# Keys of two batches placed later, one-hots of group 0 bunched, and sums of block 0 begun ahead of the main loop

### What is the reference?

```python
# x: 3125 x 256, 53125 edges src -> dst, sorted by dst
z = layernorm(x)
h = z @ w_gnn + b_gnn
agg = segment_sum(h[src], dst, 3125)
deg = maximum(segment_sum(1, dst, 3125), 1)
x = x + agg / deg
xt = layernorm(x)            # 3125 steps of one recurrent cell
xi, xg, xo = xt @ U_i + b_i, xt @ U_c + b_c, xt @ U_o + b_o
def step(h, c):              # V_i, V_c, V_o: 256 x 256
    i, o = sigmoid(xi_t + h @ V_i), sigmoid(xo_t + h @ V_o)
    g = tanh(xg_t + h @ V_c)
    c = h * c + i * g
    h = o * tanh(c)
out = x + all h
```

### Which lines change?

Keys of batches 3 and 4 are no longer placed at line 15 and turned at line 18: VectorE places them at place 92 of the main loop, and TensorE turns and ScalarE copies them at place 98. Their tiles move into `c_st`, the state of the recurrence, which GpSimd therefore clears at its turn 3 instead of before the main loop. One-hots of group 0 come three groups per line instead of two, and the counts two lines after them instead of three. From line 18 on, VectorE computes all low parts (before, it had the odd ones from 9 on), so that TensorE's subtracting matmul and ScalarE's copy fall away there. Twenty of the twenty-five sum steps of block 0 are done by TensorE at j = 26 of the front loop, into bank 7 instead of bank 0, and left out of places 4 to 23.

```diff
         c_st = sb("c_st", [P, RUN + 1, HH, CHUNKS])
+        before_c = c_st[:, :, :, :].rearrange("p a m k -> p (a m k)")
+        LATE_KEYS = (3, 5)
+        late_n = (LATE_KEYS[1] - LATE_KEYS[0]) * WIN_EDGES
+        late_win = before_c[0:WIN_ROWS, 0:2 * late_n].bitcast(I32).rearrange("p (b e a) -> p b e a", a=2, e=WIN_EDGES)
+        late_edges = before_c[:, 2 * late_n:4 * late_n]
+        late_chunk, late_key = (late_edges[0:WIN_ROWS, a * late_n:(a + 1) * late_n].rearrange(
+            "p (b e) -> p b e", e=WIN_EDGES) for a in range(2))
+        col_thr = before_c[0:WIN_ROWS, 4 * late_n:4 * late_n + WIN_BATCHES]
         line = h_flat[0:NB, 0:BLOCKS * LINE // 2].bitcast(F16).rearrange("p (j f) -> p j f", f=LINE)
...
         ps_sum = [bank[0], bank[1]]
+        EARLY_SUMS = 20
+
+        def sum_bank(turn):
+
+            return bank[7] if turn == 0 else ps_sum[turn % 2]
         ps_zT = bank[5]
...
         ps_one = bank[5]
-        KEY_ROUNDS = [(0, 1), (1, 3), (3, 5)]
+        KEY_ROUNDS = [(0, 1), (1, 3), LATE_KEYS]
+
+        def edges_of(n):
+
+            b0, b1 = KEY_ROUNDS[n]
+            if KEY_ROUNDS[n] == LATE_KEYS:
+                return late_win, late_chunk, late_key
+            return win_edges[:, b0:b1, :, :], edge_chunk[:, b0:b1, :], edge_key[:, b0:b1, :]
+
+        def edge_columns(a, b):
+
+            if b < LATE_KEYS[0]:
+                at_a = (a * WIN_BATCHES + b) * WIN_EDGES
+                return edges_p[:, at_a:at_a + WIN_EDGES]
+            at_a = a * late_n + (b - LATE_KEYS[0]) * WIN_EDGES
+            return late_edges[:, at_a:at_a + WIN_EDGES]
+
+        PLACE_LATE_KEYS, TURN_LATE_KEYS = 92, 98
         def edges_at(a, b):
...
         def low_by_dve(t):
-            return t >= 9 and t % 2 == 1
+            return t >= 9 and t % 2 == 1 or t >= 18
         def lows_dve(t):
...
             return t + 1 - lows_dve(t)
-        PLACE_KEYS, TURN_KEYS = (4, 8, 15), (6, 11, 18)
-        HOTS_FROM, HOTS_LATER = 7, 3
+        PLACE_KEYS, TURN_KEYS = (4, 8), (6, 11)
+        HOTS_FROM, HOTS_LATER = 7, 2
         WARM_FIRST, WARM_EACH = 14, 1
...
         def first_hots(j):
-            return range(max(0, 2 * (j - HOTS_FROM)), min(max(0, 2 * (j - HOTS_FROM + 1)), OUTS))
+            return range(min(max(0, 3 * (j - HOTS_FROM)), OUTS), min(max(0, 3 * (j - HOTS_FROM + 1)), OUTS))
         def first_counts(j):
...
             pool.wait_ge(before_ready, ROW_PARTS)
+            nc.gpsimd.memset(late_edges[96:P, :], -1.0).then_inc(late_pads, 1)
             nc.gpsimd.memset(edges_p[96:P, :], -1.0).then_inc(later_set, 1)
...
                 pool.wait_ge(starts_known, 1 + [b < b1 for b0, b1 in KEY_ROUNDS].index(True))
+                to = win_edges[:, b, :, :] if b < LATE_KEYS[0] else late_win[:, b - LATE_KEYS[0], :, :]
                 pool.indirect_dma_start(
-                    win_edges[:, b, :, :].rearrange("p e a -> p (e a)"), None, dst_src,
+                    to.rearrange("p e a -> p (e a)"), None, dst_src,
                     bass.IndirectOffsetOnAxis(ap=start_i[:, b:b + 1].bitcast(U32), axis=0),
...
                 halve(gb[:, n, :], 0.5)
-            nc.gpsimd.memset(c_st[:, :, :, :], 0.0).then_inc(e_start, 1)
             nc.gpsimd.memset(h16[:, 0, :, :], 0.0).then_inc(e_start, 1)
-            pool.wait_ge(edges_ps, len(KEY_ROUNDS))
+            pool.wait_ge(edges_ps, len(TURN_KEYS))
+            for b in range(*LATE_KEYS):
+                pool.wait_ge(win_edges_in[b], 16)
             pool.wait_ge(line_ps, BLOCKS)
...
             for turn in range(BLOCKS - 1):
+                if turn == 3:
+                    pool.wait_ge(edges_ps, len(KEY_ROUNDS))
+                    nc.gpsimd.memset(c_st[:, :, :, :], 0.0).then_inc(e_start, 1)
                 if turn >= 3:
...
                     act.wait_ge(sum_ps, RUN * (g - 1))
+                if i == HOT_WINDOWS - 1 and g == 1:
+                    for b in range(*LATE_KEYS):
+                        act.wait_ge(win_edges_in[b], 16)
                 n0, n = i - last, last + 1
...
                     counts_out(w + WINDOWS)
+                if w == TURN_LATE_KEYS:
+                    copy_keys(len(TURN_KEYS))
                 if w == 97:
...
                     pe.wait_ge(keys_ready, b0)
+                if KEY_ROUNDS[n] == LATE_KEYS:
+                    pe.wait_ge(late_pads, 1)
                 for b in range(b0, b1):
                     for a in (PART, KEY):
-                        at_a = (a * WIN_BATCHES + b) * WIN_EDGES
-                        mm = nc.tensor.transpose(edges_at(a, b), edges_p[:, at_a:at_a + WIN_EDGES], ident[:, :])
+                        mm = nc.tensor.transpose(edges_at(a, b), edge_columns(a, b), ident[:, :])
                 mm.then_inc(edges_ps, 1)
...
                                  start=True, stop=True).then_inc(count_ps, 1)
+
+            def sums(turn, s):
+                of = counts[turn // RUN % 2][:, turn % RUN, s, :]
+                nc.tensor.matmul(sum_bank(turn)[:, 0:D + 1], of, line[:, s, D:2 * D + 1],
+                                 start=(s == 0), stop=False, skip_group_check=True)
+                return nc.tensor.matmul(sum_bank(turn)[:, 0:D], of, line[:, s, 0:D],
+                                        start=False, stop=(s == BLOCKS - 1), skip_group_check=True)
             for j in range(BLOCKS + 3):
...
                     keep_busy(WARM_EACH)
-
-            def sums(turn, s):
-                of = counts[turn // RUN % 2][:, turn % RUN, s, :]
-                nc.tensor.matmul(ps_sum[turn % 2][:, 0:D + 1], of, line[:, s, D:2 * D + 1],
-                                 start=(s == 0), stop=False, skip_group_check=True)
-                return nc.tensor.matmul(ps_sum[turn % 2][:, 0:D], of, line[:, s, 0:D],
-                                        start=False, stop=(s == BLOCKS - 1), skip_group_check=True)
+                if j == BLOCKS + 1:
+                    pe.wait_ge(counted, OUTS)
+                    pe.wait_ge(keys_ready, KEY_ROUNDS[len(TURN_KEYS) - 1][1])
+                    pe.wait_ge(later_set, LATER)
+                    pe.wait_ge(line_low_act, lows_act(EARLY_SUMS - 1))
+                    pe.wait_ge(line_low_dve, lows_dve(EARLY_SUMS - 1))
+                    for s in range(EARLY_SUMS):
+                        sums(0, s)
             def turn_z2(t):
...
                     spread_tops(1, 3, ps_zT, 2)
+                if w == TURN_LATE_KEYS:
+                    turn_keys(len(TURN_KEYS))
                 if w == 104:
+                    pe.wait_ge(keys_ready, WIN_BATCHES)
                     pe.wait_ge(uv_hi, 6)
...
                 t, s = divmod(w - SUM_AFTER, BLOCKS)
-                if 0 <= t < BLOCKS:
+                if 0 <= t < BLOCKS and (t > 0 or s >= EARLY_SUMS):
+                    if t == 0 and s == EARLY_SUMS:
+                        pe.wait_ge(line_low_act, lows_act(BLOCKS - 1))
+                        pe.wait_ge(line_low_dve, lows_dve(BLOCKS - 1))
                     if s == 0:
...
                             pe.wait_ge(pads_set, 1)
-                        if t == 0:
-                            pe.wait_ge(later_set, LATER)
-                            pe.wait_ge(line_low_act, lows_act(BLOCKS - 1))
-                            pe.wait_ge(line_low_dve, lows_dve(BLOCKS - 1))
                         if t >= 2:
...
                     dve.wait_ge(win_edges_in[b], 16)
-                of_src, of_dst = win_edges[:, b0:b1, :, 1], win_edges[:, b0:b1, :, 0]
-                chunk, key = edge_chunk[:, b0:b1, :], edge_key[:, b0:b1, :]
+                win, chunk, key = edges_of(n)
+                of_src = win[:, :, :, 1]
                 link(nc.vector.tensor_scalar(chunk, of_src, 1.0 / STEPS, -(STEPS - 1) / (2.0 * STEPS), ALU.mult, ALU.add))
...
                     counted_op(nc.vector.scalar_tensor_tensor(
-                        out=edge_key[:, b, :], in0=win_edges[:, b, :, 0], scalar=col_thr[:, b:b + 1],
-                        in1=edge_chunk[:, b, :], op0=ALU.subtract, op1=ALU.subtract))
+                        out=key[:, b - b0, :], in0=win[:, b - b0, :, 0], scalar=col_thr[:, b:b + 1],
+                        in1=chunk[:, b - b0, :], op0=ALU.subtract, op1=ALU.subtract))
                 settle()
...
                             52: lambda: x_scales(),
+                            PLACE_LATE_KEYS: lambda: edge_places(len(PLACE_KEYS)),
                             145: count_covered}
```

More of the change, by code:

```diff
@@ L131, in bass_gnn_lstm_kernel @@
             "p (b e a) -> p b e a", b=WIN_BATCHES, a=2)
-        col_thr = early(WIN_ROWS, WIN_BATCHES)
         row_thr = early(P, NW)
@@ L264, in bass_gnn_lstm_kernel @@
         edges_ps = sem("edges_ps")
+        late_pads = sem("late_pads")
         keys_ready = sem("keys_ready")
@@ L1713, in finish @@
                 dve.wait_ge(sum_ps, turn + 1)
-                number = ps_sum[turn % 2][0:NB, D:D + 1]
+                number = sum_bank(turn)[0:NB, D:D + 1]
```

(2 more changed lines are left out.)

### Where does the old version spend its time?

One profiled execution on the slowest core, in us unless ns is written; L12 is line 12 of the kernel. 1 busy time (PEld: TensorE's weight loads), 2 busy tenths in 40 slices (PEclk: granted clock), 3 DMA queues, 4 the chain that ended last, 5 costly groups with the idle time before them and its releaser, 6 DMA issues.

```text
span 462.3 us, 15480 instructions
## 1 busy us (share of the span) xinstructions
PE 414.3 (90%) x6096; PEld 364.7 (79%) x6096; DVE 349.8 (76%) x1119; ACT 321.5 (70%) x905; POOL 186.5 (40%) x322
## 2 busy tenths in 40 slices
PE   3886988979999999999999999999788889999992
PEld 2574777868898999989898898888777778888882
DVE  4979986987897778786786834536577778888884
ACT  1675787466865767677775864564788888888881
POOL 6740750355456454574554533323122222322220
PEclk9899799999999999999999999999999999999996
DMA  7364001331000001000100000000100000110112
GB/s 191 69 147 136 2 1 33 104 103 45 33 25 3 1 1 56 4 1 1 58 1 3 1 22 35 1 3 6 53 3 4 4 4 4 59 37 26 60 58 63
DMA packets 9604, 16.91 MB, mean 37 GB/s; under 512 B 2006, under 2 KB 7451, under 8 KB 9526
## 3 DMA queue, kind: packets, MB, share of 16 engines
q1 hardware_dynamic: 8230, 14.60, 10.5%
q0 software_dynamic: 880, 0.86, 0.9%
q10 hardware_dynamic: 416, 0.39, 0.3%
HBM read 6.23 MB, written 9.61 MB: 34 GB/s over the span
## 4 chain that ended last, share of the span: by engine, by line
PE 39%; DVE 34%; ACT 12%; issue 7%; POOL 5%; DMA 2%; SPq 0%; DVEq 0%; ACTq 0%
PE bank L1251 10%; PE bank L1253 9%; PE bank L1285 9%; DVE hots L1641 6%; ACT tc L1067 6%; DVE h L1862 5%; DVE h L1899 5%; PE bank L1203 4%; DVE c_st L1857 4%; PE bank L1313 4%; POOL newton L763 2%; DMA x_sb<-in_x_dram 2%; POOL rstd L764 2%; ACT counts L904 2%; DVE h_flat L1862 1%
## 5 line engine op out<-in xcount | busy, mean ns | idle before, releaser
L1203 PE MATMUL bank<-hots 128*128 128x125 f16 x625 | 120.9, 223 | 1.5 <-ACT counts L904 1.5
L1641 DVE TENSOR_TENSOR hots<-iota,kp 128x1024 f16<-128x1024 f16 x160 | 108.6, 709 | 8.3 <-PE bank L1203 7.8
L1391 PE MATMUL bank<-h,V 128*128 128x62 f16 (+1 forms) x2952 | 100.8, 192 | 13.2 <-DVE h L1862 8.6
L1391 PEld LDWEIGHTS bank<-h,V 128*128 128x128 f16 x2952 | 92.8, 97 | 24.4 <-issue 23.0
L1251 PE MATMUL bank<-h_flat,counts 125*128 125x257 f16 x375 | 97.0, 273 | 0.4 <-ACT h_flat L892 0.4
L1253 PE MATMUL bank<-h_flat,counts 125*128 125x256 f16 x375 | 96.1, 271 | 0.0
L797 POOL TENSOR_TENSOR hc<-h_flat,c_st 128x126 f32<-128x126 f32 x80 | 34.0, 425 | 95.1 <-DVE c_st L1857 85.0
L904 ACT ACTIVATE counts<-bank 125x500 f16<-125x500 f32 x96 | 55.6, 614 | 21.2 <-PE bank L1203 20.2
L1251 PE MATMUL bank<-h_flat,gx 125*128 125x257 f16 x250 | 68.2, 273 | 0.0
L1253 PE MATMUL bank<-h_flat,gx 125*128 125x256 f16 x250 | 67.4, 270 | 0.0
L1203 PEld LDWEIGHTS bank<-hots 128*128 128x128 f16 x625 | 57.5, 98 | 9.2 <-DVE hots L1641 1.0
(11 more groups left out here) (171 smaller groups left out, 792.7 us busy)
## 6 DMA issues: line engine op xcount, KB each, us to landing
h_dram<-h_flat SPq DMA_DIRECT2D x1, 3137.2 KB
x_dram<-x_sb SPq DMA_DIRECT2D x5, 625.0 KB
x_sb<-in_x_dram SPq DMA_DIRECT2D x5, 560.0 KB
out_dram<-x_sb SPq DMA_DIRECT2D x4, 560.0 KB
out_dram<-x_sb SPq DMA_DIRECT2D x1, 336.0 KB
x_sb<-in_x_dram SPq DMA_DIRECT2D x5, 65.0 KB
out_dram<-x_sb SPq DMA_DIRECT2D x4, 65.0 KB
gx<-in_L_gnn_weight_dram ACTq DMA_DIRECT2D x1, 256.0 KB, 3.7
```

The lines of the kernel that those rows point to most:

```text
L1203: nc.tensor.matmul(ps_count[group % 3][:, pos * KEYS:(pos + 1) * KEYS], hots[:, ring, 0, g // 2, :, g % 2], hots[:, ring, 1, g // 2, 0:KEY ...
L1391: mm = nc.tensor.matmul(to[:, m % (2 * HH) * n:(m % (2 * HH) + 1) * n], V16[:, v_part, d, m * P:(m + 1) * P], h16[:, h_part, d, c0:c1], st ...
L1641: nc.vector.tensor_tensor(hots[:, k % RING, :, :, :, :].rearrange("p a h n g -> p (a h) n g"), iota[:, :, :].unsqueeze(1).to_broadcast(of) ...
```

### How fast was the old version?

| | |
|---|---|
| median of 3 runs | 464.72 us |
| profiled execution | 464.08 us, span 462.3 us |
| busy, share of the span | TensorE 414.3 us (90%), VectorE 349.8 (76%), ScalarE 321.5 (70%), GpSimd 186.5 (40%) |
| granted TensorE clock, mean | 0.981 |
| the chain that ended last | TensorE 39%, VectorE 34%, ScalarE 12%, GpSimd 5% |
| one-hots on VectorE (L1641) | 160, 709 ns each |
| count matmuls (L1203) | 625, 223 ns each |
| sum matmuls (L1251 and L1253) | 1250, 270 to 273 ns each |
| evacuations of counts on ScalarE (L904) | 160, 592 to 614 ns each |

### Did it help?

The kernel now needs 0.83% more time.

The changed kernel takes 469.83 us (median of 4 runs, 468.99 to 470.05) against 464.66 us for the kernel before in the same session. The ratio on record is 1.0083, with a 95% interval of 1.0058 to 1.0108, or about 3.9 us more; the quotient of the two medians is 1.0111, or 5.2 us more. The two measures differ, and the kernel before itself varies (its medians beside the experiments were 465.58 and 465.94 us), so the size of the loss is known to about 1 us only. 466.5 us had been forecast, 1.8 us more than before, with a range up to 469.5 us: the median lies 0.3 us above that range, the ratio taken from 464.72 us (468.6 us) inside it.

What follows compares the result with a forecast made beforehand. VectorE nearly always busy until about line 18, ScalarE from 60 to 70 us, then a VectorE and GpSimd chain; 464.7 us plus 0.5 (later chain) plus 2 (stall) less 0.7 (slack) gave 466.5 us, range 461.5 to 469.5 us.

Steps and rivals of the forecast that it cites:

- the one-hots fill VectorE until line 17: Front: ten more one-hots at 0.6 us each, less one round of keys, make VectorE leave line 17 about 3.5 us later.
- the light lines behind, 18 to 24: Front, lines 18 to 24: about 3.5 us won back, a light line taking 1.3 to 1.4 us instead of 1.8 to 1.9.
- the last low part ahead of VectorE's one-hots: End of the front: VectorE now has this too before its next one-hots; the chain starts 0.5 us later than 74.83.
- the early sums are worth nothing: Block 0: about 4.4 us comes off TensorE, but VectorE's chain sets the pace, so TensorE only waits longer.
- the late keys stall TensorE by nearly 2 us at the first gates: Place 92: keys of about 2.2 us ahead of z2T's low part stall TensorE's first gate products; most of it stays.
- later slack absorbs 0.7 us: After the later chain and the stall: some 0.7 us of their 0.5 and 2 us is absorbed by later slack.

### Why the prediction had the direction right and the size wrong

The marks used here are VectorE's first one-hot; the chain's start (VectorE's first piece behind the front, at 74.83 us before and 77.03 after); z of block 1, VectorE's second z in that chain; and TensorE's first products with V, which begin the recurrence.

**The main cause.** The loss has two parts of similar size, and each was taken away alone. With one-hots of group 0 two groups per line again, the counts three lines behind them, and all else as changed, the kernel came back from a ratio of 1.0083 to 1.0019, 3.0 us. With the late keys moved two places, behind the low part that TensorE's first gates wait for, it came back to 1.0039, 2.0 us, and TensorE's stall of 1.83 us was gone from the trace. With both, it took 0.9920 of the time before. So the rest of the change is a gain (3.7 us by this ratio, 2.2 us by the trace up to the first products with V, up to 0.5 us of it perhaps TensorE's clock), and the bunching of the one-hots and the place of the keys turn it into a loss of 3.9 us. By the traces the two together cost 89.50 - 83.57 = 5.9 us; by the ratios 5.0 us if added and 7.6 us when both are gone, with about 1.1 us of uncertainty in each ratio.

**That the one-hots fill VectorE until line 17** was right. The prediction had VectorE leave line 17 about 3.5 us later; counted from the first one-hot it was 3.9 us (63.91 - 31.63 for 59.08 - 30.70).

**That the light lines behind, 18 to 24, which have few counts and no keys left, win about 3.5 us back** came out, but partly by luck, since neither price was right: from line 18 to line 24 the front took 9.00 us instead of 12.55, which is 1.50 us per line for 2.09, where 1.3 to 1.4 for 1.8 to 1.9 had been forecast. Line 24 began 41.28 us after the first one-hot, 40.93 before. But the next term, half a microsecond for the last low part ahead of VectorE's one-hots, was too small: the way from there to the chain's start had grown from 3.20 to 4.12 us, and with the low parts divided as before it was 3.18. So the chain's start, forecast as 0.5 us later, was 1.27 us later from the first one-hot and 2.20 us later in absolute time in the two traces. Of those, 0.93 us were there before the first one-hot, in a part whose length differs from execution to execution (last section); whether the change has a share in them is open.

**What was not seen** is that with the one-hots left at two groups per line, the rest of the change makes the front about 2.3 us shorter (41.87 us from first one-hot to chain, for 44.13). The keys taken out and the low parts given to VectorE are both in that figure; no run has one without the other at two groups per line. The prediction set VectorE's later exit from line 17 against the lighter lines behind, 3.5 us each; it did not ask what the same one-hots cost if left where VectorE waited anyway. Ten groups of them cost 1.56 us in lines 18 to 22 and 5.19 us in lines 7 to 17, where VectorE is busy; the waits behind then stay empty, 7.4 us of idle VectorE instead of 3.8.

**That the early sums are worth nothing** was right: with all 25 sum steps of block 0 back in the main loop the ratio was 1.0097 (1.0068 to 1.0126), which cannot be told from 1.0083. VectorE and GpSimd set the way from the chain's start to z of block 1, 27.8 to 27.9 us in every kernel, with the early sums or without.

**That the late keys stall TensorE by nearly 2 us at the first gates** was right: 1.83 us, ended by VectorE's low part of z2T, the turned z of block 1 that TensorE multiplies by U for the gates. The Trainium skill has the rule behind it, in "PSUM — Partial Sum Buffer", section "Engine vs sequencer instructions": the queues of ScalarE, VectorE and GpSimd are strictly first in, first out. The trace agrees: the low part starts at 110.24 us, 4.2 us later than the 106.06 of before, directly behind the last operation of the keys; 2.2 of them are the later chain, the other 2.0 the keys. The four transposes of the keys on TensorE, 0.11 us apart, add some 0.4 to 0.5 us, which the sum had left out.

**That later slack absorbs 0.7 us** was wrong; it had rested on no measurement. From the first products with V to the end the two kernels take 345.8 and 346.1 us; nothing is given back. With 0.8 us for the start, 0.4 for the gates and 0.7 for the slack, the sum goes from 1.8 us to 3.7, which agrees with the ratio of 1.0083 (3.9 us, 2.7 to 5.0).

### What carries over to other kernels?

When work is taken out of a full stretch, look first at whether the work that stays still stands where the engine would wait; moving work that filled waits forward into the full stretch wastes what was gained. Count an engine's idle time from mark to mark, with busy time the same: 7.4 against 3.8 us shows the fault. A deferred piece has to go behind what another engine waits for, and here two places in one engine's order were worth 2 us.

### What did the runs show of the hardware?

The first one-hot starts at 30.70 (the kernel before), 31.58, 31.63, 31.99, 32.44, 33.39 and 33.59 us in seven profiled executions, though what differs between the kernels is nearly all behind it. TensorE's clock goes with it: a line's six products took more than 0.88 us in the first two lines in the four earliest of them, in three lines in the next, and in four lines in the two latest. The kernels of 31.63, 31.99, 33.39 and 33.59 us have the same program in this part. The busy times of the kernel before, and then of the one with the late keys moved (the seventh number is the granted clock):

```profile
18.00:22.00 4.00, 4.00 (x21) 3.30 (x20) 3.68 (x26) 1.62 (x6) 3.15 (x3) 0.57 0.27 53
22.00:26.00 4.00, 3.29 (x25) 2.44 (x23) 3.83 (x15) 3.27 (x10) 3.39 (x5) 1.00 0.73 187
```
```profile
18.00:22.00 4.00, 4.00 (x16) 2.85 (x17) 3.53 (x23) 1.91 (x6) 2.90 (x4) 0.50 0.19 43
22.00:26.00 4.00, 4.00 (x19) 3.32 (x18) 3.59 (x14) 1.54 (x5) 3.32 (x3) 0.50 0.66 164
```

At 0.50, which is 1.2 GHz, a line's six products take 1.54 us; at 1.00, 2.4 GHz, they take 0.88 us. Ahead of the low level, from 14 to 18 us, TensorE was busy for 2.37 and 1.69 of 4 us; the low level then lasted about two lines in the one execution and four in the other. The clock column does not always show this. In the changed kernel's execution it reads 1.00 where the products take 1.54 us, so the length of the products is the surer sign:

```profile
18.00:22.00 4.00, 4.00 (x17) 2.85 (x17) 3.53 (x23) 2.04 (x6) 2.88 (x4) 1.00 0.21 46
```
```profile
18.76 1.54 PE L1285 MATMUL bank<-gx 128*125 128x256 f16 x6
```

The Trainium skill, "TensorE: Matmul & The Clock Gate", part 1, "The HAM clock gate", says that activity releases the throttled clock and that the same kernel has more or fewer matmuls at the low level from run to run; these executions agree, with two to four slow lines, and 2.9 us lie between the earliest and the latest first one-hot. Absolute times of two traces therefore differ by up to some 3 us before the code does, and distances between marks inside one trace are the safer comparison: the one from the chain's start to z of block 1 was between 27.79 and 27.90 us in all seven. Even such a distance holds the clock where it falls within: from the first one-hot to the chain's start the same VectorE program took 45.40, 45.41 and 45.71 us in three executions with three groups of one-hots per line, and 41.87 and 41.38 us in two with two groups per line, where the clock fell once in the first and not in the second. Differences of half a microsecond between two traces are not evidence there; the 3.5 us of the one-hots' place is. The change also clears the late keys' pad rows on GpSimd (0.52 us) ahead of the indirect loads, whose first starts at 10.59 us instead of 10.15. No run shows whether that reaches the end.
